# First tiles of x ahead of the weights, gate tiles on GpSimd's queue, norm's activations first on ScalarE

## The chip, the cores and the metric

The kernel runs on one Trainium2 chip, on all 8 of its cores. Each core works on its own two of the 16 sequences (2 x 4096 tokens of 1024 values) with its own copy of all weights in its reads; nothing is exchanged between cores. The metric is the device time of the slowest core, in microseconds (us). Before the change it is 3402.9 us, the median of three runs (3402.01 to 3403.99).

## The reference

One layer: a layer norm, then a local attention and a quantised feed-forward network on the same normalised rows, both added to x.

```
xn = (x - mean) / sqrt(var + 1e-5)
# attention: norm again, one product for qk and v, 8 heads of 64,
# windows of 128 tokens that look at themselves and both neighbours
qkv = norm(xn) * ln_g + ln_b @ w_qkv.T ;  q = k = qk rotated and scaled
attn = softmax(mask(q @ k.T)) @ v ;  a = attn @ w_out.T
# feed-forward: every activation row is rounded to 8 bits by its own maximum,
# every weight becomes -1, 0 or 1 times the mean of |w| of its whole matrix
weight_quant(w) = clip(round(w / mean|w|), -1, 1) * mean|w|
act_quant(x)    = round(x * 127 / max|x|) / (127 / max|x|)
h = silu(xq @ wg.T) * (xq @ wu.T) ;  f = act_quant(h) @ wd.T
out = x + a + f
```

The inner size is 4096, so gate, up and down are 16 MB each in float32, w_qkv is 4 MB and w_out 2 MB. The mean of |w| needs the whole matrix before its first weight can be rounded.

## The kernel before, in words

A core takes its 8192 tokens in 64 tiles of 128 rows, with t the tile of the feed-forward's first half and tp = t - 1 the tile whose attention and down product are made beside it. All weights stay in on-chip memory for the whole run, gate, up and down as ternary float8. The steady loop is bound by products; the change lies in the head, before the loop, in which the weights are loaded, summed and rounded.

**Loads.** Weight tiles of 2 MB have names: a0 and a1 are the halves of w_qkv, a2 is w_out, g0 to g7 are gate and u0 to u7 up, each with 128 rows of 4096 values. Nine slots of 2 MB take them (`slots`, L232): five staging buffers `wide`, and the places in which later the ternary up and down weights will stand. The tuple `loads` (L234) says which tile goes into which slot, and after which semaphore the slot is free. SP issues the first five entries of the order (a0, a1, a2, g0, g1), the small constants and the rotation tables and mask (L309 to L330); GpSimd issues the rest, `loads[5:]`, from g2 on (L421), once a1 has landed. The first two tiles of x are issued by SP between a1 and a2 (L324).

**Sums.** ScalarE sums |w| in halves of a tile (`add_half`, L696, with an accumulating activation; `add_chunk` does both halves), in the order g0 to g6 and the first half of g7; VectorE does g7's second half. TensorE adds up over the partitions (`total`), VectorE makes the mean (`mean(0)`, L838), and then the gate tiles are scaled and rounded to ternary, and the up tiles are loaded into the slots that come free. Up goes through the same steps, and down through its own during tiles 0 and 1.

**Norm.** VectorE takes the moments of x's tile (`moments`, after its casts of w_qkv, L832), ScalarE makes the inverse root with Ln and Exp (`norm_scale`, L655), VectorE writes the normalised rows `rows_b` (`normalise_twice`, L930), SP transposes them by DMA into `xn2T` (L336), and TensorE projects them (L481). ScalarE's `decode_xq` (L664) overwrites `rows_b` with the rounded rows for the feed-forward, so it waits for that transpose (L666). Each engine works its list in the order in which it is written: what stands first in ScalarE's list holds up what stands behind it. ScalarE's order starts at L739.

Of the kernel before, what the change touches and what calls it, by code (L numbers as in the profile page):

```python
# [74 lines left out]
def build_nc(n_seq, wps):  # L75
# [5 lines left out]
    x_in = nc.dram_tensor("x", [TOK, D], F32, kind="ExternalInput").ap()  # L81
# [13 lines left out]
    def rows(t):  # L95
        return slice(t * 128, (t + 1) * 128)
# [8 lines left out]
    S = lambda name: st.enter_context(nc.semaphore(name))  # L105

    with st:
# [20 lines left out]
        xb = [sb(f"xb{i}", [128, D], F32) for i in range(2)]  # L128
# [55 lines left out]

        LdC = S("LdC")
        LdT = S("LdT")
        LdS = [S(f"LdS{i}") for i in range(5)]
        LdG = [S(f"LdG{i}") for i in range(9)]
        LdP = [S(f"LdP{i}") for i in range(6)]
        LdK = [S(f"LdK{i}") for i in range(12)]  # L190
# [12 lines left out]
        LdX = [S(f"LdX{i}") for i in range(2)]  # L203
# [25 lines left out]
        def half(w, i):  # L229
# [4 lines left out]
        loads = (("a0", 0, None), ("a1", 1, None), ("a2", 2, None), ("g0", 3, None), ("g1", 4, None),  # L234
                 ("g2", 5, None), ("g3", 6, None), ("g4", 7, None), ("g5", 8, None),
                 ("g6", 0, (Vwa, 1)), ("g7", 1, (Vwa, 2)), ("u7", 2, (Vwa, 3)),
                 ("u1", 4, (Vwq, 1)), ("u2", 3, (Vwq, 2)), ("u3", 8, (Vwq, 4)), ("u4", 7, (Vwq, 5)),
                 ("u5", 0, (Vwq, 6)), ("u6", 1, (Vwq, 7)), ("u0", 6, (Vwq, 8)))
# [2 lines left out]
        filled = [0] * 9  # L241
        for n, (name, slot, emptied) in enumerate(loads):
            place[name] = slots[slot]
            if n < 5:
                landed[name] = (LdS[slot], 16)
            else:
                filled[slot] += 1
                landed[name] = (LdG[slot], 16 * filled[slot])
# [10 lines left out]
        def emptied_at(w, c):  # L259
            return max(j for j, piece in enumerate(pieces) if piece[:2] == (w, c)) + 1  # L260
# [10 lines left out]
        def part_summed(p):  # L271
            if p in on_vector:
                return Vsd, on_vector.index(p) + 1
            return Ssd, p + 1 - sum(v < p for v in on_vector)
# [26 lines left out]
        def load_src(name):  # L301
            c = int(name[1])
            if name == "a2":
                return woutT.rearrange("(b p) n -> p b n", p=128)
            if name[0] == "a":
                return wqkvT[c * 512:(c + 1) * 512, :].rearrange("(b p) n -> p b n", p=128)
            return (wgT if name[0] == "g" else wuT)[rows(c), :]

        def sync_engine(e):  # L309
            def load(name, slot):  # L310
                out = slots[slot]
                if name[0] == "a":
                    out = out.rearrange("p (b n) -> p b n", n=D)
                e.dma_start(out=out, in_=load_src(name)).then_inc(LdS[slot], 16)

            e.dma_start(out=bsbuf[:], in_=b_pc).then_inc(LdC, 16)
            e.dma_start(out=gsbuf[:], in_=g_pc).then_inc(LdC, 16)
            e.dma_start(out=onesrowb[:], in_=cap["onesrowb"]).then_inc(LdC, 16)
# [1 line left out]
            e.dma_start(out=onesrow[:], in_=cap["onesrow"]).then_inc(LdC, 16)  # L320
            load("a0", 0)
            load("a1", 1)
            for t in range(2):
                e.dma_start(out=xb[t][:], in_=x_in[rows(t), :]).then_inc(LdX[t], 16)  # L324
            load("a2", 2)
            load("g0", 3)
            load("g1", 4)
            for k in tabs:
                e.dma_start(out=tabs[k][:], in_=cap[k]).then_inc(LdT, 16)
            e.dma_start(out=mask[:], in_=cap["mask"]).then_inc(LdT, 16)  # L330
# [87 lines left out]

        def gpsimd_engine(e):
            e.wait_ge(*landed["a1"])  # L420
            for name, slot, emptied in loads[5:]:  # L421
                if emptied is not None:
                    e.wait_ge(*emptied)
                if name == "g6":
                    e.wait_ge(Tbe, 4)
                elif name == "g7":
                    e.wait_ge(Tbe, 8)
                e.dma_start(out=slots[slot], in_=load_src(name)).then_inc(LdG[slot], 16)
            for p in range(16):
                if p < 6:  # L430
                    e.wait_ge(Vwq, emptied_at("u", (3, 4, 5)[p // 2]))
                else:
                    before = max(q for q in range(p) if part_slot[q] == part_slot[p])
                    e.wait_ge(*part_summed(before))
                src = wdT[parts[p] * 256:(parts[p] + 1) * 256, :].rearrange("(b p) n -> p b n", p=128)
                e.dma_start(out=part_slots[part_slot[p]].rearrange("p (b n) -> p b n", n=D),
                            in_=src).then_inc(LdP[part_slot[p]], 16)
            for row, slot, emptied in row_loads:
                e.wait_ge(*emptied)
                e.dma_start(out=row_slots[slot], in_=wdT[rows(row), :]).then_inc(LdK[slot], 16)  # L440
# [214 lines left out]
        def scalar_engine(e):  # L655
            def norm_scale(t):
                stt = xst[t % 3]
                e.wait_ge(Vst, t + 1)
                e.activation(out=stt[:, 16:18], in_=stt[:, 14:16], func=AF.Ln).then_inc(Sln0, 1)
                e.wait_ge(Sln0, t + 1)  # L660
                e.activation(out=stt[:, 18:20], in_=stt[:, 16:18], func=AF.Exp,
                             scale=-0.5).then_inc(Sln, 1)

            def decode_xq(t):  # L664
                e.wait_ge(Vxm, t + 1)
                e.wait_ge(LdXn, 16 * (t + 1))  # L666
                e.activation(out=rows_b[:], in_=xb[t % 2][:], func=AF.Identity,
                             bias=decode[:], scale=1.0).then_inc(Sxq, 1)
# [27 lines left out]
            def add_half(name, h):  # L696
                nonlocal n_sums
                e.wait_ge(*landed[name])
                if name[0] == "g":
                    unused = wg_sb[:, int(name[1]), h * 2048:(h + 1) * 2048]  # L700
                else:
                    i = n_sums - 15
                    if i >= 8:
                        e.wait_ge(Ssum, n_sums - 7)
                    unused = wu_sb[:, i % 8 // 2, i % 2 * 2048:(i % 2 + 1) * 2048]
                n_sums += 1
                col = 16 * "gu".index(name[0]) + 2 * int(name[1]) + h
                e.activation(out=unused, in_=place[name][:, h * 2048:(h + 1) * 2048], func=AF.Abs,  # L708
                             saturate=False, accum_out=wsums[:, col:col + 1]).then_inc(Ssum, 1)

            def add_chunk(name):
                add_half(name, 0)
                add_half(name, 1)
# [23 lines left out]
                             scale=wmean[:, 6:7]).then_inc(Ssc, 1)  # L737

            e.wait_ge(Vc, 2)  # L739
            add_chunk("g0")  # L740
            norm_scale(0)
            norm_scale(1)
            add_chunk("g1")
            add_chunk("g2")
            decode_xq(0)
            add_chunk("g3")
            swap_halves(0)
            for c in (4, 5, 6):
# [443 lines left out]
        with nc.Block() as blk:  # L1192
            blk.sync(sync_engine)
            blk.vector(vector_engine)
            blk.scalar(scalar_engine)
            blk.tensor(tensor_engine)
            blk.gpsimd(gpsimd_engine)
# [44 lines left out]
```

## Time and profile before

| what | value |
|---|---|
| median of the runs | 3402.9 us |
| profiled execution, its own time | 3402.4 us |
| span on its slowest core (core 5) | 3400.9 us |
| spans of the 8 cores | 3387.3 to 3400.9 us |
| TensorE busy (matmul) | 3178.7 us, 93% |
| VectorE busy | 2359.6 us, 69% |
| ScalarE busy | 1346.9 us, 40% |
| GpSimd busy | 49.5 us, 1% |
| mean of the DMA traffic | 102 GB/s |

The span goes from the first to the last instruction of a core; the profiled execution's own time is 1.5 us longer. Shares are of the whole span, so they say little of the head: it is the first 10% of the span, in which TensorE mostly stands and the DMA engines are at their highest. In the rows, PE is TensorE, DVE VectorE, ACT ScalarE, POOL GpSimd, and SPq and POOLq are the parts of SP and GpSimd that issue transfers. q1 is the queue that SP's transfers go through, q0 that of GpSimd's.

### The profile page before, as it was taken

What the parts mean: (1) busy time and instruction counts of PE and PEld (TensorE: products, weight loads), DVE (VectorE), ACT (ScalarE), POOL (GpSimd) and SP (SyncE); (2) the same over time, 40 slices, a digit from 0 to 9 for tenths busy, and PEclk for the clock granted to TensorE, in tenths of its full rate; (3) what the DMA queues carried; (4) which work ended last, traced back from release to release, by engine and by line L of the source; (5) the groups of instructions that cost most, each with busy time, mean ns of one, the idle gap of its engine ahead of it and who ended that gap; (6) DMA issues with size and microseconds to landing.
All of it is one profiled execution on the core that took longest, in us unless ns stands there. A gap on an engine that the chain in (4) does not pass through costs nothing.

```text
span 3400.9 us, 54990 instructions; the slowest of 8 cores (3387.3 to 3400.9 us)
## 1 busy us (share of the span) xinstructions
PE 3178.7 (93%) x16878; PEld 1487.5 (44%) x16878; DVE 2359.6 (69%) x4511; ACT 1346.9 (40%) x1848; POOL 49.5 (1%) x56
## 2 busy tenths in 40 slices
PE   1256999999999999999999999999999999999997
PEld 0122444444444444444444444444444444444443
DVE  2575776677677767766776677767776776777674
ACT  1765343334333333433343334333433333343432
POOL 0121000000000000000000000000000000000000
PEclk7577999999999999999999999999999999999998
DMA  9685343334434443444344344434443344344433
GB/s 311 189 235 177 80 96 90 88 86 93 94 87 85 95 91 77 96 90 93 79 96 87 87 84 95 91 88 87 93 93 85 88 94 94 76 95 92 94 73 69
DMA packets 755251, 347.80 MB, mean 102 GB/s; under 512 B 719763, under 2 KB 719892, under 8 KB 752916
## 3 DMA queue, kind: packets, MB, share of 16 engines
q1 hardware_dynamic: 745428, 286.60, 38.6%
q0 software_dynamic: 9536, 57.68, 5.2%
q8 instruction: 143, 2.34, 0.3%
q14 instruction: 144, 1.18, 0.1%
HBM read 135.47 MB, written 33.55 MB: 50 GB/s over the span
## 4 chain that ended last, share of the span: by engine, by line
PE 87%; DMA 5%; SPq 2%; DVE 2%; issue 2%; ACT 1%; POOL 0%; DVEq 0%; ACTq 0%; POOLq 0%
PE pF L524 25%; PE pF L534 25%; PE pF L595 23%; PE pS L481 7%; PE pF L603 3%; PE pS L554 2%; SPq L369 2%; DMA wide<-wgT 1%; PE pF L570 1%; DMA expT<-exp 1%; DMA xn2T<-rows_b 1%; DMA wu<-wuT 1%; DMA small<-wdT 1%; DMA wd<-wdT 1%; ACT wg L708 1%
## 5 line engine op out<-in xcount | busy, mean ns | idle before, releaser
L595 PE MATMUL pF<-wd,hqT 128*128 128x512 fp8e4 x4096 | 989.1, 382 | 24.2 <-DVE wd L889 15.2
L534 PE MATMUL pF<-wu,xqT 128*128 128x512 fp8e4 x4032 | 955.5, 380 | 2.3 <-DVE h_sb L991 2.3
L524 PE MATMUL pF<-wg,xqT 128*128 128x512 fp8e4 x4032 | 952.9, 379 | 2.0 <-ACT gsb L791 2.0
L791 ACT ACTIVATE gsb<-pF,xst 128x512 f32<-128x512 f32 x510 | 351.5, 689 | 842.1 <-PE pF L524 830.2
L524 PEld LDWEIGHTS pF<-wg,xqT 128*128 128x128 bf16 x4032 | 394.5, 98 | 478.7 <-issue 4.1
L534 PEld LDWEIGHTS pF<-wu,xqT 128*128 128x128 bf16 x4032 | 384.3, 98 | 420.7 <-issue 6.2
L991 DVE SCALAR_TENSOR_TENSOR h_sb<-pF,xst,gsb 128x512 f32<-128x512 f32 x504 | 376.8, 748 | 249.5 <-ACT gsb L791 157.6
L595 PEld LDWEIGHTS pF<-wd,hqT 128*128 128x128 bf16 x4096 | 359.3, 98 | 350.9 <-issue 38.2
L691 ACT ACTIVATE exp<-pS,nmax 128x384 bf16<-128x384 f32 (+1 forms) x512 | 279.0, 575 | 248.5 <-DVE nmax L1042 162.0
L997 DVE TENSOR_REDUCE hst<-h_sb 128x1 f32<-128x512 f32 x512 | 346.1, 676 | 0.0
L1042 DVE TENSOR_REDUCE nmax<-pS 128x1 f32<-128x384 f32 (+1 forms) x512 | 281.2, 549 | 55.1 <-DVE pS L1038 1.4
L675 ACT ACTIVATE hq_b<-h_sb,decode 128x1024 bf16<-128x1024 f32 x256 | 292.2, 1142 | 1.7 <-DVE h_sb L1021 1.7
L481 PE MATMUL pS<-wqkv,xn2T 128*128 128x512 bf16 x1024 | 236.2, 384 | 56.9 <-DMA xn2T<-rows_b 56.3
L681 ACT COPY qk<-qk 128x256 bf16<-128x256 bf16 x64 | 26.0, 406 | 592.5 <-DVE qk L1067 592.5
L1038 DVE TENSOR_TENSOR pS<-pS,mask_s 128x256 f32<-128x256 f32 x480 | 203.6, 424 | 0.0
L554 PEld LDWEIGHTS pS<-krot,qrot 128*128 128x128 bf16 x1504 | 122.7, 98 | 132.4 <-issue 28.8
L1053 DVE RECIPROCAL rsum<-pF 128x4 f32<-128x4 f32 x128 | 23.3, 182 | 226.7 <-PE pF L570 221.5
L570 PEld LDWEIGHTS pF<-vaug,expT 128*128 128x128 bf16 x1504 | 112.7, 98 | 141.4 <-issue 36.8
L554 PE MATMUL pS<-krot,qrot 128*128 128x128 bf16 x1504 | 167.6, 220 | 5.4 <-ACT exp L691 3.8
L481 PEld LDWEIGHTS pS<-wqkv,xn2T 128*128 128x128 bf16 x1024 | 96.9, 99 | 170.9 <-issue 64.7
L1021 DVE TENSOR_SCALAR h_sb<-h_sb,hst 128x2048 f32<-128x2048 f32 x128 | 163.9, 1282 | 6.8
L791 ACT ACT_TABLE_LOAD x64 | 82.1, 1283 | 162.0 <-PE pF L524 162.0
(129 smaller groups left out, 1914.8 us busy)
## 6 DMA issues: line engine op xcount, KB each, us to landing
xb<-x SPq DMA_DIRECT2D x64, 512.0 KB, 4.2
xr<-x SPq DMA_DIRECT2D x64, 512.0 KB, 4.2
y<-xr SPq DMA_DIRECT2D x64, 512.0 KB, 3.8
wd<-wdT POOLq DMA_DIRECT2D x12, 1024.0 KB, 9.4
wide<-wuT POOLq DMA_DIRECT2D x5, 2048.0 KB, 17.9
expT<-exp SPq DMA_TRANSPOSE x512, 2.3
small<-wdT POOLq DMA_DIRECT2D x15, 512.0 KB, 5.6
wide<-wqkvT SPq DMA_DIRECT2D x2, 2048.0 KB, 13.7
```

Of the source, the lines that this page charges most:

```text
L481: mm = e.matmul(out=pS[half][:], lhsT=xn2T[:, k * 128:(k + 1) * 128], rhs=wqkv_sb[:, k, cols], start=(k == 0), stop=(k == 7))
L524: mm = e.matmul(out=bank(2 * n + 2), lhsT=xqT[t % 2][:, k * 128:(k + 1) * 128], rhs=wg_sb[:, k, n * 512:(n + 1) * 512], start=(k == 0), st ...
L534: mm = e.matmul(out=bank(2 * n + 3), lhsT=xqT[t % 2][:, k * 128:(k + 1) * 128], rhs=wu_sb[:, k, n * 512:(n + 1) * 512], start=(k == 0), st ...
L554: mm = e.matmul(out=pS[h % 4][:, c * 128:(c + 1) * 128], lhsT=qrot[tp % 2][c][:, h * 128:(h + 1) * 128], rhs=krot[(tp + c - 1) % 3][:, h * ...
L595: e.matmul(out=bank(nb), lhsT=hqT[:, k * 128:(k + 1) * 128], rhs=wd_sb[:, k, nb * 512:(nb + 1) * 512], start=first, stop=False)
L675: e.activation(out=hq_b[:, part], in_=h_sb[:, part], func=AF.Identity, bias=decode[:], scale=1.0).then_inc(Shq, 1)
L691: e.activation(out=exp_sb[h % 4][:, lo:hi], in_=pS[h % 4][:, lo:hi], func=AF.Exp, bias=nmax[:, h:h + 1], scale=1.0).then_inc(Sx, 1)
L791: e.activation(out=g_sb[n % 2][:], in_=source, func=AF.Silu, scale=xst[t % 3][:, 25:26]).then_inc(Ss, 1)
L991: e.scalar_tensor_tensor(out=h_sb[:, n * 512:(n + 1) * 512], in0=source, scalar=xst[t % 3][:, 26:27], in1=g_sb[n % 2][:], op0=OP.mult, op1 ...
L997: chained(e.tensor_reduce(out=hst[t % 2][:, n:n + 1], in_=h_sb[:, n * 512:(n + 1) * 512], axis=AX.X, op=OP.max, apply_absolute_value=True))
L1038: chained(e.tensor_tensor(out=outer, in0=outer, in1=mask[:].rearrange("p (w n) -> p w n", n=128), op=OP.add))
L1042: e.tensor_reduce(out=nmax[:, h:h + 1], in_=out[:, lo:hi], axis=AX.X, op=OP.max, negate=True).then_inc(Vmax, 1)
```

## The change

SP issues the first two tiles of x ahead of everything. It issues a0, a1 and a2 as before, and no gate tile any more; its rotation tables and the mask now follow a2 directly. GpSimd issues all gate tiles, g0 and g1 first, still released by the landing of a1. On ScalarE both norm_scale calls stand ahead of all sums, and the decode of x's tile 0 moves from behind g2 to behind g0. The first three entries of `loads` have a semaphore of SP's, the others one of GpSimd's.

```diff
-        LdS = [S(f"LdS{i}") for i in range(5)]
+        LdS = [S(f"LdS{i}") for i in range(3)]
...
-            if n < 5:
+            if n < 3:
                 landed[name] = (LdS[slot], 16)
...
+            for t in range(2):
+                e.dma_start(out=xb[t][:], in_=x_in[rows(t), :]).then_inc(LdX[t], 16)
             e.dma_start(out=bsbuf[:], in_=b_pc).then_inc(LdC, 16)
...
             load("a0", 0)
             load("a1", 1)
-            for t in range(2):
-                e.dma_start(out=xb[t][:], in_=x_in[rows(t), :]).then_inc(LdX[t], 16)
             load("a2", 2)
-            load("g0", 3)
-            load("g1", 4)
             for k in tabs:
...
             e.wait_ge(*landed["a1"])
-            for name, slot, emptied in loads[5:]:
+            for name, slot, emptied in loads[3:]:
...
             e.wait_ge(Vc, 2)
-            add_chunk("g0")
             norm_scale(0)
             norm_scale(1)
+            add_chunk("g0")
+            decode_xq(0)
             add_chunk("g1")
             add_chunk("g2")
-            decode_xq(0)
             add_chunk("g3")
             swap_halves(0)
```

## Rows read from the trace of the kernel before

**Rows 1.** The page, section 2: busy tenths in 40 slices.

```profile
PE   1256999999999999999999999999999999999997
```

**Rows 2.** Busy time by stretch: stretch, length, busy us per engine, clock, DMA, GB/s.

```profile
1000.00:3000.00 2000.00, 1996.42 (x10758) 944.14 (x10757) 1438.37 (x2817) 765.76 (x1102) 0.00 (x0) 1.00 0.42 89
```

**Rows 3.** Chain of waits, 53 to 200 us: start, length, what.

```profile
60.95 27.11 DMA xn2T<-rows_b
...
95.41 11.56 ACT wg L708 x13
...
107.21 0.22 PE pS L444 x2
...
136.49 25.98 DMA wu<-wuT
```

**Rows 4.** Timeline of ScalarE: start, length, instruction, idle time before it and releaser.

```profile
53.29 1.28 ACT L708 ACT_TABLE_LOAD   x1 [53.29 <-DMA wide<-wgT]
...
58.39 0.19 ACT L659 ACTIVATE xst<-xst 128x2 f32<-128x2 f32 x1
...
88.15 1.15 ACT L667 ACTIVATE rows_b<-xb,decode 128x1024 bf16<-128x1024 f32 x1 [15.10 <-DMA xn2T<-rows_b]
89.21 1.90 ACT L708 ACTIVATE wg<-wu 128x2048 fp8e4<-128x2048 f32 x1
...
92.99 0.39 ACT L681 COPY qk<-qk 128x256 bf16<-128x256 bf16 x1
...
106.77 0.19 ACT L708 ACTIVATION_READ_ACCUMULATOR wg<-wide 128x1 f32 x1
```

**Rows 5.** By tile, 0 to 200 us, issue to landing: mask, xn2T, xb.

```profile
DMA to landing us min/median/max: 65.7/65.7/65.7
...
DMA to landing us min/median/max: 2.8/14.9/27.1
...
DMA to landing us min/median/max: 4.4/17.3/18.3
```

**Rows 6.** Transfers of 0:26, 26:66, 66:83, 83:89, 86:89, 0:87 us: packets, MB, share.

```profile
q0 software_dynamic: 3, 0.05, 0.8%
...
DMA packets 1177, 13.64 MB, mean 341 GB/s; under 512 B 192, under 2 KB 192, under 8 KB 396
...
DMA packets 742, 5.61 MB, mean 330 GB/s; under 512 B 405, under 2 KB 405, under 8 KB 405
...
q0 software_dynamic: 371, 5.52, 96.8%
q1 hardware_dynamic: 371, 0.08, 2.3%
...
q1 hardware_dynamic: 1323, 0.35, 58.2%
...
q1 hardware_dynamic: 606, 0.15, 24.2%
...
q0 software_dynamic: 1008, 14.68, 49.4%
```

**Rows 7.** Timeline of SP's issues, 0 to 30 us.

```profile
1.07 0.39 SPq L316 DMA_DIRECT2D bsbuf<-b_pc  x1
...
3.27 0.93 SPq L314 DMA_DIRECT2D wide<-wqkvT  x2
4.25 1.54 SPq L324 DMA_DIRECT2D xb<-x  x2
...
6.41 9.55 SPq L314 DMA_DIRECT2D wide<-wgT  x2
...
21.49 1.21 SPq L330 DMA_DIRECT2D mask_s<-mask  x1
```

**Rows 8.** Timeline of VectorE, 0 to 100 us.

```profile
20.45 2.74 DVE L832 TENSOR_SCALAR wqkv<-wide,gsbuf 128x1024 bf16<-128x1024 f32 x4 [3.62 <-DMA wide<-wqkvT]
...
65.96 2.28 DVE L1093 CAST wout<-wide 128x4096 bf16<-128x4096 f32 x1
```

**Rows 9.** Timeline of GpSimd's issues, 0 to 60 us.

```profile
20.98 1.66 POOL L428 DMA_DIRECT2D wu<-wgT  x2 [20.28 <-DMA wide<-wqkvT]
...
30.50 0.53 POOL L428 DMA_DIRECT2D wide<-wgT  x1 [6.16 <-PE pF L456]
```

## The prediction

> **What bounds the kernel now.** I read the page first [rows 1]. TensorE is busy in tenths of 9 from the fourth slice to the end, and from 1000 to 3000 us it works 1996.42 of 2000 us at the full granted clock [rows 2]: in the steady part nothing but TensorE counts, and this change touches no instruction of it. What can change is the head, some 330 us before TensorE is full. A microsecond lost or won there goes through to the end in full unless the head has slack, so the chain of waits through the head comes next [rows 3]. The reader is to see its stations. It goes through the transpose of xn (issued 60.95, 27.11 us to land), then through ScalarE's sums of |gate| (the last 13 instructions are 11.56 us of it), TensorE's total at 107.21, the ternary pieces and the loads of the up weights, whose last needs 25.98 us. All of these stand behind the gate mean at 107.5 us, so **the start of that mean is the number to forecast**; from there on the order and the dependencies are those of before.
>
> ScalarE's timeline [rows 4] shows what sets it. ScalarE stands until 53.29 for g0, and later 15.10 us in front of the decode of x's tile 0, which waits for the transpose. The decode starts at 88.15 us; behind it come g3, g4, g5, g6 and half of g7, and they end at 106.97. When ScalarE reaches the decode, g0, g1 and g2 are done.
>
> **Why the transpose takes 27 us.** A later transpose in a quiet queue lands in 2.8 us [rows 5]. This one does not, and the transfers by stretch say why [rows 6]. SP's queue (q1) and GpSimd's (q0) share the engines one packet for one packet: 371 against 371 between 66 and 83 us, although a packet of q0 is mostly 16 KB (5.52 MB over 371, small completions among them) and one of q1 some 220 bytes. So a small transfer on SP's queue costs turns, not bytes. Still on SP's queue from 66 us are four rotation tables, the mask and the transpose: 371 + 1323 = 1694 packets up to 89 us, which fits 5 x 128 rows of the tables, 1024 packets of the transpose and about 30 of completions. Queues are served in order, since the mask, issued at 21.49, landed 65.7 us later at 87.2 [rows 5], just ahead of the transpose. Only when q0 runs dry, at 86 us, do the remaining small ones rush through, 606 packets from 86 to 89; the transpose is down at 88.06.
>
> **The change, part by part.**
>
> *x first on SP's queue.* The first big transfer is now issued at 1.07 instead of 3.27 us [rows 7]: 2.2 us of otherwise nearly idle DMA engines gained. x's landing goes from some 22.5 to some 6 us, but the moments stand behind the casts of wqkv on VectorE, and those behind a1, so norm's start stays. a1 is now behind 1 MB of x; before, x came last of the three and landed about 22.5 (4.25 + 18.3, [rows 5, 7]), so a1 lands near 22.5 - 2.2 = 20.3, as before (20.45, the start of VectorE's second set of casts [rows 8]). GpSimd's first issue, released by a1, so stays near 21, and its first packets near 26 (3 of them before 26 us, [rows 6]). Cost nothing; a2 (2 MB) runs in between, so the engines don't stand.
>
> *g0 and g1 moved from SP's queue to GpSimd's.* The two issues (9.55 us) go from SP, where nothing waits for them, and two of 0.5 to 0.8 us come to GpSimd, ahead of g2 [rows 7, 9]. The bytes are the same. What moves is where they queue. g0 lands at some 26 + 6.3 = 33 us instead of 53 (2.1 MB at 330 GB/s is 6.3 us). q0 now has nine loads, g0 to g7 and u7, of 128 rows and 16 completions each: 1296 turns (seven loads make 7 x 144 = 1008 in the last row of [rows 6]). q1 has, after a2, the 1694 small packets. At one for one they are **not** through when q0 runs dry: about 1694 - 1296 = 400 are left. So the transpose still lands with the end of q0's loads, just as now. u7 stays part of that: it waits for wout's cast at 65.96, which now comes near 38, and is in the queue long before q0 is dry.
>
> *When is q0 dry.* The same bytes must move in either order. The start is 2.2 us earlier. Against it, 27 us of 16 KB packets on both queues (part of a stretch at 341 GB/s) become 16 KB against tiny ones (330 GB/s, [rows 6]): 27 x (341/330 - 1) = 0.9 us later. The tail has 400 instead of 606 packets: 2.1 x 400/606 = 1.4, 0.7 us earlier. The transpose lands at 88.06 - 2.2 + 0.9 - 0.7 = **86.1 us**, 2.0 earlier. Bounds: a start not used because DMA ramps up anyway (0), and the small-packet penalty at twice its size, give 89.2; no penalty gives 85.2.
>
> *Norm's activations ahead of all sums.* ScalarE's four small ones (0.19 to 0.21 us each, [rows 4]) now run near 27 us, not at 58.39. VectorE then makes rows_b near 34, where now it is ready at 60.9 for SP's issue, and SP issues the transpose near 35. By the count above that is 26 us early for nothing: it waits behind tables and alternates with 16 KB packets. The table load of 1.28 us may come twice with the new order of functions; ScalarE stands from 35 to 86 us, so it is hidden, and would cost 1.3 us if a load fell behind the decode.
>
> *The decode moved from behind g2 to behind g0.* This is the part that costs. ScalarE is in order. It waits in the decode until the transpose lands, with g1 and g2 landed at 40 and 46 us and unsummed behind it. After the decode it then has two chunks more: one chunk is 93.0 - 89.21 = 3.79 us [rows 4], so **+7.6 us**. Others wait for ScalarE too, yet VectorE's queue and scales, TensorE's first projection and x's tile 1 hang on the same landing and have their work done by 103, before ScalarE's end.
>
> **Sum.** The gate mean moves by 7.6 - 2.0 = +5.6 us, to 113.1. Behind it u1 is issued by the first ternary piece, the up loads fill the queue (330 GB/s), the last lands 26 us after its issue [rows 3]: no slack, all shift alike. The span becomes 3400.9 + 5.6 = 3406.5, the profiled time 3402.4 + 5.6 = 3408.0, and with the 0.5 us that the median (3402.9) lies above that run, 3408.5. From the two bounds of the landing (85.2 and 89.2) the mean moves +4.7 to +8.7: 3407.6 to 3411.6.
>
> On the queues: the Trainium skill's page DMA: Bandwidth & Descriptors, section Issuing engines are not separate DMA queues, says that transfers of all issuing engines run on the same 16 DMA engines and interleave, so that another issuer only saves issue time. By that rule the moved gate tiles win nothing in when the last byte is down, and the trace agrees: 330 and 341 GB/s with either mix of queues.
>
> **Rivals.**
>
> *A, the transpose overtakes (faster).* If an engine took a group of small packets in one turn of SP's queue, the 1694 would need a few turns, not 106 per engine, and the transpose would land near 45 us. Then ScalarE is bound by landings: g7 near 26 + 8 x 6.3 = 77, its half sum 2.1 us, the mean near 80, 27 us earlier, and the time 3376. For it: that nothing in the trace says the tables and the transpose always went row by row outside these 17 us. Against: 371 to 371 within them. It decides when the landing falls below 88.15 - 7.6 = 80.6, and gets 0.05. The page DMA: Bandwidth & Descriptors of the Trainium skill, section Queues, rings and completion order, has such a rule: an engine drains a whole packet, typically 9 to 17 descriptors, from one queue before it switches; by that rule A comes true if each small row is one descriptor, while the trace's counts show turns of single rows.
>
> *B, a wash.* Between a2's end and GpSimd's first packets there is a gap, and the tables slip through it. a2 needs 2.1 MB at 341 GB/s, 6.2 us, some of it ahead of a1's landing; q0 starts 5 us after that landing. While q0 is empty small rows pass at some 290 per us (606 in 2.1), so a gap of 1.4 us on every engine brings the 400 left over to nothing, and with 2.2 us all 640 table rows are gone. Then the transpose's 1054 turns at 371/17 = 21.8 per us are 48 us from 28: landed at 77, the mean at 107.5 + 7.6 - 11.1 = 104, 3399.4. With a gap of 1.5 us it lands near 84: +3.5, 3406.4. Against: the last of 16 engines counts, and it has no gap if its part of a2 is late; without one the forecast holds. I put 3402 for this case.
>
> *C, slower still.* The gate tiles on one queue beside tiny rows move at 310 instead of 330 GB/s. The stretches above hold for other mixes only in part, and 20 GB/s is about twice what lies between them. The nine loads are 18.9 MB: 61.0 instead of 57.3 us, 3.7 us more, the mean at +9.3 and 3412.2. It is a case of its own from 2 us on.
>
> *D, the shift is absorbed.* If something else than the gate mean held the up weights, the time would be 3403. The chain shows no such wait.
>
> **How the numbers follow.** Forecast 0.62, A 0.05, B 0.17, C 0.12, D 0.04. Predicted: 3408.5. The range 3401.0 to 3413.0 leaves out A, the far end of B and the worse third of C; the forecast's own is 3407.6 to 3411.6. A measurement of this kernel can tell about 0.2% from no change, 6.8 us here; that lies above the forecast but within its bounds. Slower by over 0.2% is most of C and a quarter of the forecast, 0.11 + 0.16 = 0.27; faster is A with a little of B, 0.06; same 0.67.
>
> **What would show it.** ScalarE's table load at about 26 us and the first chunk near 33. q0 with 9 x 144 packets to about 85 us, q1 paired with it one for one. The idle time in front of the decode near 50 us, released by the transpose, the decode at 86 to 87. Six and a half chunks behind it, 26.4 us from the decode's start to the end of the sums, and TensorE's total near 112.8. u0 landed near 168. Wrong would be: the transpose down before 80 us; more than 1.1 packets of q1 to one of q0 while both have work; the mean within 2 us of 107.5; or another time from the mean to the end than 3400.9 - 107.5 = 3293.4 us.

## The result: slower than the range, 1.0048 of the time before

The changed kernel took 3417.46 and 3419.55 us, against 3397.36 to 3404.41 us before: 1.0048 of the time, interval 1.0027 to 1.0070. Runs in which the cores of a die showed a lower granted clock (five of the changed kernel, 3511 to 3954 us) are left out here and in every ratio and median below. The forecast was 3408.5, range 3401 to 3413. The profiled execution took 3419.55 us; its slowest core is core 6, with a span of 3418.0.

Every core does the same work, yet the spans of the cores lie up to 30.5 us apart, against 13.6 in the kernel before (span and mean clock):

```profile
core 1: 3415.1 us, clock 0.965
...
core 3: 3394.8 us, clock 0.968
core 4: 3387.5 us, clock 0.969
...
core 6: 3418.0 us, clock 0.964
core 7: 3393.2 us, clock 0.970
```

ScalarE of the changed kernel on core 6, the timeline (answers to [rows 4]):

```profile
34.99 1.91 ACT L706 ACTIVATE wg<-wide 128x2048 fp8e4<-128x2048 f32 x1 [5.94 <-DMA wide<-wgT]
...
97.83 1.15 ACT L665 ACTIVATE rows_b<-xb,decode 128x1024 bf16<-128x1024 f32 x1 [58.94 <-DMA xn2T<-rows_b]
98.88 1.89 ACT L706 ACTIVATE wg<-wide 128x2048 fp8e4<-128x2048 f32 x1
...
124.00 0.19 ACT L706 ACTIVATION_READ_ACCUMULATOR wg<-wide 128x1 f32 x1
```

The gate mean is VectorE's first instruction on the total. On core 5 of the kernel before, and then on core 6 of the changed one:

```profile
107.53 0.16 DVE L838 TENSOR_REDUCE wtot<-pS 1x1 f32<-1x16 f32 x1 [4.76 <-PE pS L444]
...
124.76 0.16 DVE L836 TENSOR_REDUCE wtot<-pS 1x1 f32<-1x16 f32 x1 [12.49 <-PE pS L442]
```

g0 is summed from 34.99 us (forecast: near 33), and then ScalarE stands for 58.94 us until the transpose is down at 97.83; the forecast was 86.1. From there to the gate mean it is 124.76 - 97.83 = 26.9 us. SP and GpSimd of the changed kernel on core 6 (answers to [rows 7, 9]); first SP:

```profile
1.06 0.86 SPq L317 DMA_DIRECT2D xb<-x  x2
...
35.18 19.26 SPq L334 DMA_TRANSPOSE xn2T<-rows_b  x1
```

The transpose is ready to go at 35.18, as forecast, but SP needs 19.26 us to issue it. GpSimd (the last three issues are g6, g7 and u7):

```profile
26.46 0.53 POOL L426 DMA_DIRECT2D wide<-wgT  x1
35.22 0.92 POOL L426 DMA_DIRECT2D wide<-wgT  x1 [8.23 <-issue]
43.13 0.53 POOL L426 DMA_DIRECT2D wide<-wuT  x1 [6.99 <-DVE wout L1091]
```

On core 3, at 3394.8 us, both look different. SP:

```profile
33.88 2.06 SPq L334 DMA_TRANSPOSE xn2T<-rows_b  x1
```

and ScalarE:

```profile
80.30 1.15 ACT L665 ACTIVATE rows_b<-xb,decode 128x1024 bf16<-128x1024 f32 x1 [42.01 <-DMA xn2T<-rows_b]
```

The issue takes 2 us, and the transpose is down at 80.30. What lies between the two kinds of core is a stretch in which the DMA engines hardly move. The transfers of the changed kernel from 43 to 53 us, in 40 slices, on core 0:

```profile
DMA  9199000101001010010100101001010010100101
GB/s 199 67 133 67 0 0 0 67 0 67 0 1 66 0 67 0 1 66 0 68 0 0 68 0 68 0 0 68 0 68 0 0 68 0 68 0 0 68 0 67
...
q0 software_dynamic: 23, 0.34, 31.7%
q1 hardware_dynamic: 22, 0.01, 0.3%
```

and on core 3:

```profile
DMA  9977969699399394999957949969499791969939
...
q0 software_dynamic: 262, 3.77, 98.3%
q1 hardware_dynamic: 262, 0.07, 2.9%
```

From 44 us core 0 starts one pair of packets every 0.63 us, a small row of SP's queue and a 16 KB one of GpSimd's: one engine moves, and fifteen finish nothing. The packets' own records show it directly. Before the change no 16 KB packet of the head takes over 3 us. In the changed kernel, nine to fifteen 16 KB packets of GpSimd's queue take over 4 us on each of five cores. All but five of them begin between 39.8 and 45.6 us (those five up to 55), and the longest of each core lasts 12.7 to 18.9 us. On a core they end nearly together. Worked out per core from these records and SP's timeline, in us (a long packet is one of over 4 us):

| core | issue of the first transpose | last row of the mask starts | long packets | they end | decode | gate mean |
|---|---|---|---|---|---|---|
| 0 | 34.99 to 47.18 | 52.3 | 15, to 12.7 us | 53.4 | 93.85 | 120.79 |
| 1 | 34.06 to 48.92 | 53.4 | 13, to 15.3 | 55.2 | 95.34 | 122.28 |
| 2 | 34.32 to 52.92 | 57.4 | 9, to 18.5 | 59.2 | 96.91 | 123.84 |
| 3 | 33.88 to 35.93 | 39.1 | none | | 80.30 | 107.23 |
| 4 | 34.01 to 35.82 | 38.5 | none | | 81.18 | 108.11 |
| 5 | 33.77 to 50.94 | 55.4 | 15, to 17.4 | 57.2 | 95.65 | 122.59 |
| 6 | 35.18 to 54.44 | 58.9 | 11, to 18.9 | 60.7 | 97.83 | 124.76 |
| 7 | 34.41 to 36.34 | 28.6 | none | | 80.08 | 107.02 |

On each of the five cores the long packets end 6.2 to 6.3 us after SP has finished issuing the transpose, and 1.1 to 1.8 us after the last row of the mask has started.

The small rows show where the engines stand. The four tables and the transpose both consist of rows of 256 bytes; 512 of them belong to the tables, and one is a constant. On core 5 the count stands at 573 from 50.4 to 56.7 us: all table rows and 60 of the transpose's 1024, four for each of fifteen engines. The next of its rows starts at 56.7 us, when the last engine is through its part of the mask, and at 57.20 all the long packets end within 0.02 us. Core 0 shows the same, with 60 rows up to 47.2 us, the next at 52.9, and the end at 53.4. So the stopped engines were inside the transpose, each some four rows deep, and went on 0.5 us after the last one had entered it.

### The profile page after: what moved, and what is told of

It reads as the page before. It is cut to its first block, busy times and chain, and to the rows that moved or that the text cites. A ratio compares the mean times of both kernels' runs of the same rounds, so it can differ in the third digit from the quotient of the medians.

```text
span 3418.0 us, 54924 instructions; the slowest of 8 cores (3387.5 to 3418.0 us)
## 1 busy us (share of the span) xinstructions
PE 3169.8 (93%) x16812; PEld 1488.6 (44%) x16878; DVE 2359.7 (69%) x4511; ACT 1344.0 (39%) x1848; POOL 50.9 (1%) x58
## 4 chain that ended last, share of the span: by engine, by line
PE 86%; DMA 4%; issue 2%; DVE 2%; SPq 2%; another core or an unknown queue 2%; ACT 1%; POOL 0%; DVEq 0%; ACTq 0%; POOLq 0%
PE pF L522 25%; PE pF L532 25%; PE pF L593 22%; PE pS L479 6%; PE pF L601 3%; PE pS L552 2%; DMA expT<-exp 1%; SPq L367 1%; PE pF L568 1%; DMA wu<-wuT 1%; SPq L375 1%; DMA small<-wdT 1%; DMA wd<-wdT 1%; ACT wg L706 0%
## 5 line engine op out<-in xcount | busy, mean ns | idle before, releaser
L1040 DVE TENSOR_REDUCE nmax<-pS 128x1 f32<-128x384 f32 (+1 forms) x512 | 281.2, 549 | 55.2 <-DVE pS L1036 1.4
L479 PE MATMUL pS<-wqkv,xn2T 128*128 128x512 bf16 x960 | 222.3, 385 | 75.3 <-DMA xn2T<-rows_b 64.0
L679 ACT COPY qk<-qk 128x256 bf16<-128x256 bf16 x64 | 25.9, 404 | 593.9 <-DVE qk L1065 593.9
L568 PEld LDWEIGHTS pF<-vaug,expT 128*128 128x128 bf16 x1504 | 112.5, 98 | 142.7 <-issue 38.3
## 6 DMA issues: line engine op xcount, KB each, us to landing
wide<-wuT POOLq DMA_DIRECT2D x5, 2048.0 KB, 20.8
```

The costliest lines, as they stand in the source:

```text
L479: mm = e.matmul(out=pS[half][:], lhsT=xn2T[:, k * 128:(k + 1) * 128], rhs=wqkv_sb[:, k, cols], start=(k == 0), stop=(k == 7))
L1040: e.tensor_reduce(out=nmax[:, h:h + 1], in_=out[:, lo:hi], axis=AX.X, op=OP.max, negate=True).then_inc(Vmax, 1)
```

## The theories

**Theory S.** x ahead of the weights puts a2 last among SP's big loads, right when GpSimd's first packets arrive at 26 to 27 us. Engines that are through with a2 by then run the small rows of the tables at once (the mask's first row starts at 25.9 to 27.0 us). An engine that is late must take its 40 rows (8 of each of the five small transfers) one for one with 16 KB packets, until 52 to 59 us. SP cannot finish issuing the transpose while that engine's part of its queue is full. The others have reached the transpose and stand in it, and with them the gate tiles stop. **Rival R.** The nine loads on GpSimd's queue (g7 waits 8.23 us in the issue above), or a blocked issue as such, cause the stall. A second question is what the decode's move costs by itself.

## The experiments

All but two start from the changed kernel. Every ratio is to the kernel before, timed again beside the run. Times by core are those of one profiled execution of each version.

**Tables and mask behind the second transpose.**

```diff
             load("a2", 2)
-            for k in tabs:
-                e.dma_start(out=tabs[k][:], in_=cap[k]).then_inc(LdT, 16)
-            e.dma_start(out=mask[:], in_=cap["mask"]).then_inc(LdT, 16)
...
             turn_xn(1)
+            for k in tabs:
+                e.dma_start(out=tabs[k][:], in_=cap[k]).then_inc(LdT, 16)
+            e.dma_start(out=mask[:], in_=cap["mask"]).then_inc(LdT, 16)
```

> The changed kernel, but SP issues the four rotation tables and the mask behind the second transpose of xn instead of behind a2, so nothing with small rows stands ahead of the first transpose. Theory S (the stall): the 16 KB packets that take 12 to 19 us from 40 us on, on cores 0, 1, 2, 5 and 6, come because some engines have gone through the tables and stand in front of the transpose, while the last ones still hold table rows and SP cannot finish issuing the transpose. Without tables ahead no packet is over 5 us, the first transpose's issue takes some 2 us, it lands at 80 to 84 us on all cores, the gate mean is at 107 to 110, spans 3390 to 3403. Rival R (nine loads on GpSimd's queue, whose g7 waits 8 us for room, stall by themselves): the long packets stay, landing 94 to 98, mean 121 to 125, time near 3418.

Measured: 1.0007 of before (0.9993 to 1.0021), median 3406.9 us. No packet of the head takes over 4 us on any core. The issue takes 1.5 to 1.8 us, the decode starts at 83.2 to 85.4 on all eight, and the mean at 110.2 to 112.3 is up to 2 us above what was expected. SP on core 2 of this run:

```profile
34.42 1.79 SPq L330 DMA_TRANSPOSE xn2T<-rows_b  x1
```

GpSimd's nine loads are untouched, so they alone don't cause the stall; the rows ahead of the transpose are needed.

**Decode back behind g2.**

```diff
             add_chunk("g0")
-            decode_xq(0)
             add_chunk("g1")
             add_chunk("g2")
+            decode_xq(0)
```

> The changed kernel with the decode of x's tile 0 back behind g2. Both theories of the stall keep it: long packets from about 40 us on most cores, the first transpose down at 94 to 98 us there and at 80 elsewhere. From the decode's start to the gate mean it is 19.4 us as before, not 26.9: mean at 113.5 to 117.5 on the cores with the stall, and the time 7.6 us below the changed kernel, near 3411. If the two chunks behind the decode cost nothing, the mean stays at 121 to 125 and the time at 3418.

Measured: 1.0015 (0.9994 to 1.0036), median 3410.0 us. The stall stays, on seven cores here. It is not equally long on all of them: on four the longest packets take 16.0 to 17.8 us and the decodes start at 96.2 to 96.9, on three they take 5.0 to 9.8 us and the decodes start at 85.6 to 90.2. From the decode to the mean it is 19.4 us on every core (116.31 - 96.94 on core 6). The two chunks moved behind the decode cost the mean their full 7.5 us.

**Both edits together.**

> The changed kernel with both edits: tables and mask behind the second transpose, decode back behind g2. By theory S the transpose lands at 80 to 84 us on all cores and the mean follows 19.4 us behind it, 100 to 103, 4 to 7 us ahead of the kernel before: 3396 to 3399. By rival R it is as the run with the decode alone, near 3411.

Measured: 0.9988 (0.9977 to 0.9999), median 3398.8 us. Decodes start at 82.6 to 84.6, the means at 101.9 to 103.9. The two causes add up: the latest mean of all cores is at 124.8 us in the changed kernel, 12.4 earlier without the rows ahead, 8.5 earlier without the two chunks behind, and 20.8 earlier with both edits. Without these two, the rest of the change is barely faster than before (its interval ends at 0.9999).

**GpSimd's first issue released by a0.**

```diff
-            e.wait_ge(*landed["a1"])
+            e.wait_ge(*landed["a0"])
```

> The changed kernel, but GpSimd's first issue is released by a0's landing instead of a1's, some 6 us earlier. Then its queue has packets on every engine before a2 is through, and no engine runs ahead through the tables: all alternate one for one with 16 KB packets and stay together. Theory S: no packet over 5 us, the transpose lands with the end of GpSimd's loads plus 1 to 2 us, near 86, as the prediction had it, mean at 112 to 114, time 3407 to 3411. Rival R: the stall comes some 6 us earlier or stays, landing over 92.

Measured: one run, 3411.6 us, so there is no ratio. Its core spans are 3386.9 to 3410.1, the decodes start at 84.1 to 88.0 and the means at 111.0 to 114.9. SP on core 4:

```profile
33.94 44.30 SPq L334 DMA_TRANSPOSE xn2T<-rows_b  x1
```

The issue is blocked for 44.30 us, more than twice as long as in the changed kernel, and packets over 4 us are single ones, on five cores, of at most 6.1 us (none over 5 was expected). A blocked issue alone therefore doesn't stall the engines for long. It takes engines that are far apart, and here they come to the transpose within a few us of each other, as the table below shows. This is the state of affairs that the prediction reckoned with, and its numbers (86.1 and 113.1) lie in the middle of what this run shows.

**GpSimd's first issue released by a2**, the same line with `landed["a2"]`.

> The changed kernel, but GpSimd's first issue is released by a2's landing instead of a1's. Then its first packets come some 5 us after the last engine is through a2, and the tables pass on every engine in that gap; no engine has rows left when SP issues the transpose. Theory S: the issue takes 2 us, no packet over 5 us on any core; the transpose has 1054 turns from 35 us on, 82 to 86 us; the decode behind g0 puts the mean at 109 to 113, 3404 to 3409, although the gate loads end 5 us later. Rival R: stalls stay as in the changed kernel, landing over 94.

Measured: no packet over 4 us. The mask's rows pass at 26 to 30 us on all cores, the issues take 1.4 to 1.8 us, decodes start at 85.8 to 90.2 and the means at 112.7 to 117.1, some 4 us later than expected. From 20 to 40 us the transfers move 234 to 322 GB/s, against 332 to 345 in the changed kernel, as the queues have no work for a few us. With the rows gone everywhere before the transpose goes out, the stall is gone too. So both ends are free of a long one, all engines slow through the rows or all fast, and the mixture has it. The timed ratio, 1.0019 with 0.9981 to 1.0058, shows no difference to the kernel before.

**Three of the five small transfers ahead:** the q tables stay ahead of the first transpose, the k table and the mask go behind the second.

> The changed kernel, but only three of the five small transfers (the q tables, 384 rows) stand ahead of the first transpose; the k table and the mask go behind the second one. A dose between none (no stall) and five (stall to 53 to 61 us). An engine that had no gap needs 24 turns of 0.73 us for them from some 27 us on, so it is through at about 45 us. Theory S: on the cores that have such an engine the long packets start near 40 us as in the changed kernel but end by 44 to 49 us, none is over 8 us; the first transpose is down at 82 to 88 us on all cores and the mean at 109 to 115. If the stall has a length of its own, it lasts 12 to 19 us here too.

Measured: 1.0018 (1.0007 to 1.0029), median 3410.5 us. Three cores stall, with packets of up to 7.8, 7.1 and 12.4 us that end at 47.6, 47.0 and 51.5; five don't. Decodes there start at 87.9 to 92.1, elsewhere at 81.9 to 84.7, and the means are at 108.8 to 119.1. Three fifths of the rows give 7 to 12 us in this execution, against 12 to 19 in the changed kernel's. That fits a dose but is weak evidence for one, since the run with the decode back, with all the rows, had three cores with 5 to 10 us. The third core's 12.4 us, its decode at 92.1 and its mean at 119.1 are above what was expected (8, 88 and 115), so 0.73 us a turn is not exact for the slowest engine: SP's issue on that core ran from 33.07 to 45.97.

**x first, alone, on the kernel before.**

> The kernel before with one part of the change: SP issues the first two tiles of x ahead of everything. If the 2.2 us of earlier start reach the gate mean, it is at 104 to 106 us instead of 105 to 108 and the time 3401 to 3402. If a1's later landing (1.3 us later in the changed kernel than before) eats it up, the mean and the time stay, 3403. No stalled packets by either theory, since SP's queue has 16 KB gate tiles ahead of the tables on all engines.

Measured: 0.9993 (0.9972 to 1.0014). Means at 106.0 to 108.0, against 105.1 to 107.8 before. The earlier start brings nothing. GpSimd's first packets come at 26.4 to 30.1 us instead of 24.7 to 26.1, since a1 lands later. That there would be no stalled packets held on seven cores; core 5 has seven of them, of 4.2 to 5.8 us, which end at 86.5.

**g0 and g1 moved, alone, on the kernel before.**

> The kernel before with one part of the change: g0 and g1 issued by GpSimd. x and a2 still stand behind a1 on SP's queue, 3 MB, so GpSimd's packets are there before SP's queue has come to the tables on any engine. Theory S: engines stay together, no packet over 5 us, the transpose lands with the end of GpSimd's loads, 86 to 88 us, and with the decode behind g2 the mean is at 105 to 108: no change, 3401 to 3405. Rival R (nine loads in GpSimd's queue, or a transpose issue blocked by full room, stall by themselves): long packets from about 45 us and a mean over 112, 3409 or more.

Measured: 0.9987 (0.9961 to 1.0013), so no difference in time is shown, but the expectation of no long packets missed. Seven cores have two to twelve of them, the longest of each 4.4 to 9.3 us, ending at 75 to 76; the mask's rows are spread over 11 to 15 us on each core (59.0 to 74.0 on core 6) against some 3 us in the kernel before. The decodes start at 87.5 to 93.1 and the means at 106.9 to 112.5, up to 4.5 us later than expected. Engines drift apart in a long one-for-one stretch even without a gap. SP on core 6:

```profile
43.64 23.46 SPq L334 DMA_TRANSPOSE xn2T<-rows_b  x1
```

The issue is over at 67.10, and the long packets of this core end at 75.8, 8.7 us later and 1.8 us after the mask's last row. On five cores they only begin 1.3 to 5.2 us after the issue has ended. So the end of SP's issue is not what releases the stopped engines; they wait for the last engine. The packet records of five versions say the same. The mask stands just ahead of the transpose, so the distance in time from the transpose's first row to the mask's last says how far apart the engines are at least:

| version | issue of the transpose, us | distance, us | longest 16 KB packet, us |
|---|---|---|---|
| before | 19.9 to 23.0 | 1.4 to 2.7 | 2.2 |
| x first, alone | 27.2 to 29.5 | 2.1 to 4.9, on core 5 6.9 | 2.0, on core 5 5.8 |
| GpSimd released by a0 | 40.9 to 45.1 | 2.4 to 6.6 | 1.6 to 6.1 |
| g0 and g1 moved, alone | 22.6 to 26.1 | 4.4 to 8.2 | 3.9 to 9.3 |
| changed kernel, its five slow cores | 12.2 to 19.3 | 9.7 to 16.4 | 12.7 to 18.9 |

From version to version the length of the stall goes with the distance, and not with the length of the issue.

**The gate mean off the transpose.** On top of both edits: ScalarE sums all of gate ahead of the decode, and VectorE and TensorE make the mean ahead of their work on the first projection. ScalarE's second decode and its `swap_halves` move back, and u1 waits for the transpose of xq's first tile. Only a part of the edit is shown.

```diff
 # TensorE
-            project(0, 0)
-            project(0, 1)
             e.wait_ge(Ssum, 15)
...
             spread(0)
+            project(0, 0)
+            project(0, 1)
 # VectorE
+            add_weights("g7", 2048, DI, 15)
+            mean(0)
+            take_mean(0)
+            for j in range(4):
+                ternary(j)
             take_qk(0)
 # GpSimd
+                elif name == "u1":
+                    e.wait_ge(LdXq[0], 16)
```

> The run with both edits, and the gate mean taken off the transpose: ScalarE sums all gate tiles ahead of the decode, VectorE sums its half of g7 and makes the mean and the first four ternary pieces ahead of the first qk bias, TensorE totals ahead of the first projection, the second decode of x moves behind the scaling of u7, and GpSimd's first up load waits for the first xq transpose. The mean is then bound by the gate tiles' landings: g7 down at about 77 us, the mean at 79 to 83 instead of 103, the loads of up start near 90 instead of 110, time 3376 to 3384. If the transposes between up loads come in the way (the second one of xn alternates with them), the mean of up moves less, 3385 to 3395.

Measured: 0.9990 (0.9970 to 1.0009), median 3407.1 us, so neither of the expected times came. The first half came true: the mean is at 81.3 to 83.6 on all cores, some 20 us ahead of the run with both edits. Then the gain is lost. xn's second transpose now goes out at 102 to 104 us amid the up loads, and packets of 5 to 20 us stand between 114 and 146 on six of eight cores. The mean of up lies at 148 us on the two cores without them and at 152 to 169 on the others.

**The same, with the second transpose ahead of the up loads.** ScalarE decodes right behind its gate sums, VectorE turns one ternary piece instead of four first, and GpSimd's u1 waits for the landing of xn's second transpose. The last of the three edits:

```diff
-                    e.wait_ge(LdXq[0], 16)
+                    e.wait_ge(LdXn, 32)
```

> The gate mean off the transpose again, but now no transpose of the head meets up loads: VectorE turns only one ternary piece ahead of the first qk bias, ScalarE's decode stands right behind its gate sums, and GpSimd's first up load waits until the second transpose of xn has landed. Theory S: the mean stays at 81 to 84 us, the second transpose of xn lands at 96 to 100, no packet over 5 us from there to the mean of up, the up loads start near 98 instead of 110 and the mean of up is at 147 to 152 instead of 160 to 163: 12 us below the run with both edits, 3385 to 3391. If the stall among up loads had another cause than the transpose, it stays, with a mean of up over 157 on some cores and 3395 or more.

Measured: **0.9947** (0.9926 to 0.9968), median 3388.6 us of three runs, the spans of the profiled execution 3371.0 to 3388.5. No packet of the head takes over 4 us. VectorE of this run on its slowest core, 1 (starts of the two totals):

```profile
81.65 0.16 DVE L834 TENSOR_REDUCE wtot<-pS 1x1 f32<-1x16 f32 x1 [0.47 <-PE pS L443]
...
149.56 0.16 DVE L834 TENSOR_REDUCE wtot<-pS 1x1 f32<-1x16 f32 x1 [0.57 <-PE pS L443]
```

The second mean, that of up, is at 145.6 to 149.7 us, 11 to 17 us ahead of the same core in the run with both edits. GpSimd on the same core:

```profile
97.01 2.38 POOL L427 DMA_DIRECT2D wide<-wuT  x1 [53.26 <-DMA xn2T<-rows_b]
```

Keeping the up loads off the transpose costs GpSimd a wait until 97.01 and still wins against letting them meet. Three things changed together here, and what each of them is worth wasn't measured. This version is faster than the kernel before and than the changed one.

## Why the prediction was wrong, step by step

*The bound and the number to watch.* Held. On the slowest core of each kernel the gate mean moved from 107.5 to 124.8 us, by 17.2, and the span from 3400.9 to 3418.0, by 17.1; from the mean to the end it is 3293.2 us, where the prediction had 3293.4. From core to core this last stretch differs by up to 14 us in either kernel, so a single core's span says less: core 6's mean moved by 19.6 us and its span by 29.9.

*The decode behind g0, +7.6 us.* Held: 26.9 against 19.4 us from the decode to the mean, and the run with the decode back takes just that away from this stretch.

*One for one, small rows cost turns.* Held (262 to 262 on core 3, 23 to 22 on core 0).

*When is q0 dry, the transpose at 86.1, bounds 85.2 and 89.2.* **This is the step that failed.** It took the 16 engines as one queue with one state. It assumed that "a2 (2 MB) runs in between, so the engines don't stand", and where rival B says that "the last of 16 engines counts", a late engine delays only itself. The runs show that a late engine holds the others: they stand in the transpose until it has come through its own rows and entered it too. That put the transpose at 93.9 to 97.8 on five cores, 8 to 12 us beyond the forecast, with the gate loads themselves delayed. The run released by a0, where the engines come to the transpose nearly together, gave 84.1 to 88.0.

*x first, 2.2 us gained.* Missed. a1 was to land as before. By VectorE's second set of casts it landed 0.3 to 2.5 us later, on core 6 at 22.0 instead of 19.6, and the run with this part alone shows no gain in time. With g0 and g1 gone from behind a2, it also made the gap: in the run with g0 and g1 moved and x still behind a1, the mask's first row starts only at 58 to 62 us, and the longest packet is 9.3 us.

*Rival B* came true on cores 3, 4 and 7: the tables slipped through, the transpose was down at 80.1 to 81.2 and the mean at 107.0 to 108.1, near the wash that B forecast. Part of that may be luck: these cores moved 392 to 398 GB/s from 40 to 70 us while others stood, and with the tables late, where no core stalls, all moved 340 to 348 and the means are at 110.2 to 112.3. B wanted the gap on every engine; where only some had it, the opposite of its gain came out. As the slowest core is the metric, three good cores of eight are worth nothing. *Rival C* named the right side with the wrong mechanism. It wanted 310 GB/s beside tiny rows; the run released by a0, where GpSimd's packets meet them without a long stall, moves 334 to 342 GB/s from 40 to 70 us. *A* fell: the two queues' packets go one for one (262 to 262), and no transpose was down before 80 us.

On 0.2% most of the weight was on no change, 0.67, and 0.27 on slower; the time rose by 0.48%, beyond the forecast and beyond C.

On the transpose: the Trainium skill's page DMA: Bandwidth & Descriptors, section Rules for kernel authors, says that a transpose next to ordinary DMAs needs nothing; that row of its table is on transposes that corrupt each other. On time these runs differ: ordinary rows ahead of the transpose, unevenly gone through, put its landing 8 to 12 us beyond the forecast on five cores of the changed kernel.

What stays open is why an engine stops there. The runs show where it stands, for how long and what ends it, not the part that makes it wait. Four rows is no fixed limit either: in the kernel before, where GpSimd's queue was dry by then, 422 to 505 rows of the transpose had started before the mask's last. Nor do the records name an engine, so which one comes late, and why on some cores and not on others, isn't known. For the packets of up to 20 us in the run with up loads beside the second transpose, no rows of tables stood ahead; what set the engines apart there wasn't tested.

## What to carry to other kernels

Be wary of small rows ahead of a DMA transpose in its queue while another queue is full of large packets. Read each core, and how far its engines are apart when they come to the transpose, not the mean of all: the kernel before had the same rows ahead and no stall, as its engines came to the transpose within 3 us. Before moving a transfer to another queue, ask which queue runs dry first at that moment, and whether it does so on every engine. And keep an in-order engine's unrelated work ahead of its wait for a transpose: the two sums moved behind the wait were paid in full, and a mean that doesn't need the transpose came 20 us earlier when it was taken off it.

## What the runs showed of the hardware

- Engines that reach a DMA transpose early stood in it until the last one came: fifteen 16 KB packets of another queue lasted 14.2 to 17.4 us and ended within 0.02 us of each other (changed kernel, core 5), while a sixteenth engine went on with a pair of packets every 0.63 us.
- A transpose's issue blocked for 44.30 us did no such thing (released by a0, core 4, longest packet 4.3 us), and in the run with g0 and g1 moved the stalls outlasted the issue by 6 to 10 us.
- While other cores stalled, the free ones moved more: 392 to 398 GB/s on cores 3, 4 and 7 of the changed kernel from 40 to 70 us, against 341 to 343 on the same cores of the kernel before.
